# First stage of a four-layer kernel: the states of the selective scan taken in pairs

### Which function is being tuned?

```python
xc = silu(conv1d_b + causal_conv(xs, conv1d_w))       # xs, z = split(tn @ in_w + in_b)
dbc = xc @ xproj_w
dt = softplus(dbc[..., :R] @ dt_w + dt_b)
Bm = dbc[..., R:R + N]
Cm = dbc[..., R + N:]
dA = exp(dt[..., None] * A)
dBx = dt[..., None] * Bm[:, :, None, :] * xc[..., None]
def step(h, inp):
    dA_t, dBx_t, C_t = inp
    h = dA_t * h + dBx_t
    return (h, einsum('bdn,bn->bd', h, C_t))
_, ys = scan(step, h0, (dA, dBx, Cm))
y = (ys + xc * D_ssm) * silu(z)
out = y @ out_w + out_b
```

### What was edited?

The states are taken two at a time. One VectorE product covers two PSUM banks and now writes to SBUF (`u`); one scan covers both states, 512 + 1 + 512 columns, where dA is zero in the middle column and `u` holds there the second state's carried value, so that the scan starts anew. That value is put there by a new ScalarE instruction for each pair (`carry`). The banks of B are released by the product instead of by the scan. One GpSimd instruction weighs both states. The decays run 4 states ahead instead of 3. On TensorE the sums, the taps of the convolution and the projection come one or two steps later; on VectorE `gated` comes ahead of the scan of the third pair. The large SBUF area is 32 columns wider.

```diff
     NB = 4
-    LEAD = 3
+    LEAD = 4
+    NP = NS // 2
+    SEG = CH + 1
+    PAIR = 2 * SEG - 1
     KEEP = G.KEEP
...
                                                    xnc[:].rearrange("p a f -> p (a f)")))
-        XF = G.X[:].rearrange("p b f -> p (b f)")
-
-        def slots(first, n):
-            return XF[:, first * HW:first * HW + n * CH].rearrange("p (n t) -> p n t", t=CH)
-        dA, hc, h, Cb = slots(2, NDA), slots(3, NHC), slots(4, NS), slots(6, NS)
+        u = sb("m_u", [P, 2, 2 * SEG])
+
+        def slots(first, n, width):
+            return G.ROOM[:, first:first + n * width].rearrange("p (n t) -> p n t", t=width)
+        at_hc = KEEP * HW + NDA * SEG
+        at_h = at_hc + NHC * CH
+        dA, hc = slots(KEEP * HW, NDA // 2, 2 * SEG), slots(at_hc, NHC, CH)
+        h, Cb = slots(at_h, NP, 2 * SEG), slots(at_h + NS * SEG, NS, CH)
+
+        def halves(pair):
+            return pair.rearrange("p (s t) -> p s t", t=SEG)[:, :, 0:CH]
         pf = [ctx.enter_context(nc.psum_tensor(f"m_pf{i}", [P, CH], F32)) for i in range(2)]
...
 
-        s.B, s.dA, s.U, s.S, s.HC, s.sum = (sem(n) for n in ("B", "dA", "U", "S", "HC", "sum"))
+        s.B, s.dA, s.U, s.S, s.HC, s.sum = (sem(n) for n in ("B", "dA", "U_pair", "S_pair", "HC_pair", "sum"))
+        s.carry = sem("carry")
         s.norm, s.xn, s.c_out = sem("norm"), sem("xn"), sem("c_out")
...
         TWO_AHEAD = ("norm", "halo", "centre", "variance", "deviation", "normalise")
-        CONV_AT = {7: 1, 8: 1, 10: 1, 11: 1, 13: 1, 15: 1}
-        SUM_AT = {4: (0, 1), 6: (2, 3), 7: (4, 5), 8: (6,), 9: (7,), 10: (8,), 11: (9,), 12: (10,), 13: (11,), 14: (12,),
-                  15: (13,)}
-        LATE_SUM_AT = {0: 14, 1: 15}
+        CONV_AT = {8: 1, 9: 1, 11: 1, 12: 1, 14: 1, 15: 1}
+        SUM_AT = {6: (0, 1), 7: (2, 3), 8: (4, 5), 9: (6,), 10: (7,), 11: (8,), 12: (9,), 13: (10,), 14: (11,), 15: (12,)}
+        LATE_SUM_AT = {0: 13, 1: 14, 2: 15}
 
...
                 after(pool, s.c_out, g)
-                after(pool, s.HC, NS * (g - 1) + 7)
+                after(pool, s.HC, NP * (g - 1) + 3)
                 pool.tensor_tensor(bcs[32:64, par, :], bcf[32:64, par, :], bcs[32:64, par, :].bitcast(F32),
...
                 after(pool, s.xc, g)
-                after(pool, s.U, 16 * g - 16, 1)
+                after(pool, s.U, NP * g - NP, 1)
                 pool.tensor_tensor(dtx[:, par, :], dt[:, par, :], xc[:, par, :], ALU.mult).then_inc(s.dtx, 1)
...
                     for q in range(4):
-                        after(sp, s.HC, NS * g + 4 * q + 3, NS)
+                        after(sp, s.HC, NP * g + 2 * q + 1, NP)
                         sp.dma_start(Cb[:, 4 * q:4 * q + 4, :].rearrange("p n t -> p (n t)"),
...
                 def sum_state(g, n):
-                    after(pe, s.HC, NS * g + n)
+                    after(pe, s.HC, NP * g + n // 2)
                     if n == 0:
...
                         after(pe, s.blo, g)
-                    after(pe, s.S, NS * g + n, NB)
+                    after(pe, s.U, NP * g + n // 2, NB // 2)
                     pe.matmul(pB[:, n % NB, :], T.pick[:, n:n + 1].to_broadcast([P, P]), bcs[:, par, :],
...
                             sum_state(g - 1, LATE_SUM_AT[n])
-                        if prev and n == 3:
+                        if prev and n == 5:
                             project_out(g - 1, c - 1)
...
                 after(act, s.border, 0)
+                for j in range(NDA // 2):
+                    act.activation(dA[:, j, CH:SEG], T.zero[:, 0:1], ACT.Copy)
 
...
                 def decay(g, n, par):
-                    m = NS * g + n
                     if n == 0:
                         after(act, s.dt, g)
-                    after(act, s.S, m, NDA)
-                    act.activation(dA[:, n % NDA, :], dt[:, par, :], ACT.Exp, scale=T.A[:, n:n + 1]).then_inc(s.dA, 1)
+                    after(act, s.S, NP * g + n // 2, NDA // 2)
+                    act.activation(halves(dA[:, n // 2 % (NDA // 2), :])[:, n % 2, :], dt[:, par, :], ACT.Exp,
+                                   scale=T.A[:, n:n + 1]).then_inc(s.dA, 1)
+
+                def carry(g, c, j):
+                    after(act, s.S, NP * g + j, 2)
+                    act.activation(u[:, j % 2, CH:SEG], T.zero[:, 0:1] if c == 0 else h[:, j, PAIR - 1:PAIR],
+                                   ACT.Copy).then_inc(s.carry, 1)
 
...
                     for n in range(NS):
+                        if n % 2 == 0:
+                            carry(g, c, n // 2)
                         if n < NS - LEAD:
...
                             decay(g + 1, n + LEAD - NS, 1 - c % 2)
-                        if n == 3:
+                        if n == 4:
                             direct_term(g, c)
-                        if prev and n == 4:
+                        if prev and n == 6:
                             result(*prev)
...
             def _(pool):
-                def weigh(g, n):
-                    m = NS * g + n
-                    after(pool, s.S, m)
-                    if n % 4 == 0:
-                        pool.wait_ge(s.C[n // 4], 16 * g + 16)
-                    after(pool, s.sum, m, NHC)
-                    pool.tensor_tensor(hc[:, n % NHC, :], h[:, n, :], Cb[:, n, :], ALU.mult).then_inc(s.HC, 1)
+                def weigh(g, j):
+                    after(pool, s.S, NP * g + j)
+                    if j % 2 == 0:
+                        pool.wait_ge(s.C[j // 2], 16 * g + 16)
+                    after(pool, s.sum, NS * g + 2 * j + 1, NHC)
+                    first = 2 * j % NHC
+                    pool.tensor_tensor(hc[:, first:first + 2, :], halves(h[:, j, :]), Cb[:, 2 * j:2 * j + 2, :],
+                                       ALU.mult).then_inc(s.HC, 1)
 
...
                     for n in range(NS):
-                        weigh(g, n)
-                        if prev and n == 6:
+                        if n % 2 == 1:
+                            weigh(g, n // 2)
+                        if prev and n == 8:
                             result(*prev)
...
                 def chunk(g, b, c, prev, parts_ahead):
-                    def product(n):
-                        m = NS * g + n
-                        after(dve, s.B, m)
-                        if n == 0:
+                    def product(j):
+                        after(dve, s.B, NS * g + 2 * j + 1)
+                        if j == 0:
                             after(dve, s.dtx, g)
-                        dve.tensor_tensor(pB[:, n % NB, :], dtx[:, c % 2, :], pB[:, n % NB, :], ALU.mult).then_inc(s.U, 1)
+                        after(dve, s.S, NP * g + j, 2)
+                        first = 2 * j % NB
+                        dve.tensor_tensor(halves(u[:, j % 2, :]), dtx[:, c % 2:c % 2 + 1, :].to_broadcast([P, 2, CH]),
+                                          pB[:, first:first + 2, :], ALU.mult).then_inc(s.U, 1)
                     product(0)
-                    for n in range(NS):
-                        m = NS * g + n
-                        if n + 1 < NS:
-                            product(n + 1)
-                        after(dve, s.U, m)
-                        after(dve, s.dA, m)
-                        if n % 4 == 0:
-                            after(dve, s.HC, m + 3, NS)
-                        dve.tensor_tensor_scan(h[:, n, :], dA[:, n % NDA, :], pB[:, n % NB, :],
-                                               T.zero[:, 0:1] if c == 0 else h[:, n, CH - 1:CH],
+                    for j in range(NP):
+                        if j + 1 < NP:
+                            product(j + 1)
+                        if prev and j == 2:
+                            gated(*prev[0::2])
+                        after(dve, s.U, NP * g + j)
+                        after(dve, s.dA, NS * g + 2 * j + 1)
+                        after(dve, s.carry, NP * g + j)
+                        after(dve, s.HC, NP * g + j, NP)
+                        dve.tensor_tensor_scan(h[:, j, 0:PAIR], dA[:, j % (NDA // 2), 0:PAIR], u[:, j % 2, 0:PAIR],
+                                               T.zero[:, 0:1] if c == 0 else h[:, j, CH - 1:CH],
                                                ALU.mult, ALU.add).then_inc(s.S, 1)
-                        if prev and n == 2:
-                            gated(*prev[0::2])
 
...
             return ctx.enter_context(nc.sbuf_tensor(name, shape, dt))
-        G.X = sb("X", [P, B, HW])
+        G.ROOM = sb("X", [P, B * HW + 32])
+        G.X = G.ROOM[:, 0:B * HW].rearrange("p (b f) -> p b f", b=B)
         G.stats = sb("stats", [P, B, NCH, 6])
...
```

### What does the profiler show before the change?

How to read it: one execution, slowest core, us unless ns; L and a number is a source line. 1 busy time by engine, 2 the same in 40 slices (tenths; PEclk the granted TensorE clock), 3 DMA queues, 4 the chain that set the end, 5 groups by cost and what they waited for, 6 DMA issues and landing times. The chain is left out here.

```text
span 6982.6 us, 91527 instructions
## 1 busy us (share of the span) xinstructions
PE 5733.7 (82%) x21659; PEld 3235.8 (46%) x21659; DVE 5302.5 (76%) x12779; ACT 3572.5 (51%) x7357; POOL 4109.3 (59%) x3880
## 2 busy tenths in 40 slices
PE   5999999999998999999999777767677767676542
PEld 2444444444446888888886333333333333333221
DVE  6999999999995555566665577777878787777767
ACT  4878888887875531122221444444545454544433
POOL 4999999999891000010000377777777777777773
PEclk9999999999999999999999988889898988888665
DMA  5455444444442000010000577777878787878777
GB/s 194 169 181 181 167 172 164 172 165 171 169 172 102 3 4 0 0 50 0 0 0 6 170 246 240 237 241 230 253 222 261 220 264 209 267 219 250 223 209 286
DMA packets 325623, 1132.63 MB, mean 162 GB/s; under 512 B 58859, under 2 KB 59901, under 8 KB 283300
## 3 DMA queue, kind: packets, MB, share of 16 engines
q0 software_dynamic: 188224, 629.56, 30.5%
q1 hardware_dynamic: 136948, 498.69, 19.8%
HBM read 997.72 MB, written 130.29 MB: 162 GB/s over the span
## 5 line engine op out<-in xcount | busy, mean ns | idle before, releaser
L1276 POOL DMA_INDIRECT d_ring<-corner_table,d_idx_now x2304 | 2209.6, 959 | 895.4 <-issue 814.4
L980 POOL TENSOR_TENSOR X<-X 128x512 f32<-128x512 f32 x1024 | 1288.6, 1274 | 172.1 <-DVE X L1018 155.2
L1322 ACT ACTIVATE d_mix<-d_ring,d_w_now 128x128 f32<-128x128 f32 x2304 | 735.4, 390 | 1215.1 <-DMA d_ring<-corner_table,d_idx_now 1150.5
L1474 PE MATMUL d_ps_s<-small,d_mix 128*128 128x128 f32 x2304 | 443.8, 324 | 927.2 <-DVE d_mix L1646 923.2
L281 PE MATMUL prop_ps<-prop_parts,prop_w_hi 128*128 128x496 f32 (+2 forms) x4536 | 1141.1, 396 | 0.0
L1018 DVE TENSOR_TENSOR_SCAN X<-X,m_pB 128x512 f32<-128x512 f32 x896 | 1134.9, 1272 | 0.0
L874 PE MATMUL m_pY<-X,small 128*128 128x512 f32 x2048 | 1040.6, 605 | 90.2 <-POOL X L980 89.8
L1646 DVE SCALAR_TENSOR_TENSOR d_acc<-d_ring,d_w_now,d_mix 128x128 f32<-128x128 f32 x2304 | 663.5, 356 | 561.9 <-ACT d_mix L1322 543.4
L1474 PEld LDWEIGHTS d_ps_s<-small,d_mix 128*128 128x128 f32 x2304 | 291.2, 162 | 1449.4 <-DVE d_mix L1646 824.0
L281 PEld LDWEIGHTS prop_ps<-prop_parts,prop_w_hi 128*128 128x128 f32 x4536 | 818.0, 189 | 161.9
L225 ACT ACTIVATE prop_parts<-X 128x256 fp32r (+1 forms) x512 | 276.6, 541 | 1176.6 <-DVE X L309 1176.0
(11 more groups left out here) (232 smaller groups left out, 7868.1 us busy)
## 6 DMA issues: line engine op xcount, KB each, us to landing
X<-c_scratch SPq DMA_DIRECT2D x256, 1024.0 KB, 4.9
corner_table<-d_tT SPq DMA_DIRECT2D x248, 256.0 KB, 3.8
d_ring<-corner_table,d_idx_now POOLq DMA_INDIRECT x2304
X<-in_x SPq DMA_DIRECT2D x8, 2048.0 KB, 15.5
m_res<-in_x SPq DMA_DIRECT2D x64, 256.0 KB, 4.5
x_scratch<-m_res SPq DMA_DIRECT2D x64, 256.0 KB, 2.1
x_scratch<-X SPq DMA_DIRECT2D x8, 2048.0 KB, 8.6
b_x<-x_scratch POOLq DMA_DIRECT2D x16, 1024.0 KB, 11.9
```

Source lines behind the costliest of these rows:

```text
L980: pool.tensor_tensor(hc[:, n % NHC, :], h[:, n, :], Cb[:, n, :], ALU.mult).then_inc(s.HC, 1)
L1276: pool.indirect_dma_start(out=ring[:, m % RING, :], out_offset=None, in_=flat, in_offset=bass.IndirectOffsetOnAxis(ap=idx_now[:, c % 2, m: ...
L1322: r0 = act.activation(R[:, k % 3, t, :], ring[:, m % RING, 0:P], ACT.Copy, scale=w_now[:, c % 2, 4 * m:4 * m + 1])
L1474: turned = pe.transpose(ps_s[k % 3][:, t, :], R[:, k % 3, t, :], G.ident)
```

### How fast was the old version?

| | before |
|---|---|
| time, median of 3 runs | 6987.4 us (6981.59 to 6988.43) |
| profiled execution: time, span | 6984.48 us, 6982.6 us |
| busy share of the span | TensorE 82%, VectorE 76%, GpSimd 59%, ScalarE 51% |
| 1000 to 1500 us, inside the first stage: busy | TensorE 476.59, VectorE 464.56, GpSimd 453.86, ScalarE 402.50 us |

### What happened to the run time?

Run time went up by 12.5%.

The kernel after takes 7861.6 us (median of 8 runs, 7858.61 to 7866.16), the kernel before in the same series 6988.77 us (8 runs). The ratio is 1.125, 95% interval 1.1238 to 1.1263: 873 us more.

The account below looks back on a forecast made before the run. VectorE was taken to set the first stage's pace: 27.6 us of own work plus 6.5 us of waits make 34.1 us a chunk, 2.7 more than before, times 64 chunks 173 us; hence 7160 us, range 6920 to 7270.

Parts of the forecast that it names:

- the price of what goes and stays: VectorE, first stage: a pair's product and scan take 3.37 instead of 3.54 us, a chunk saves about 1.35 us.
- a release of PSUM banks: On the way to a faster kernel: banks released earlier, with the moved sums, absorb the coarser steps; waits stay near 1.9 us.
- Coarser hand-overs: First stage: waiting for whole pairs, among banks, GpSimd's weighing, carries and TensorE, brings some 6.5 us of waits a chunk.
- ahead of the second product: VectorE, start of a chunk: a pair's second product waits about 2 us for its bank before the first scan can start.
- the 3.9 us: Before the change, the bank of state 3 was filled only 3.9 us after the next chunk's first product had started.
- TensorE's sums and projection bunch later: TensorE, first stage: sums and projection crowd together later in the chunk; no size of its own given.
- The carries hold VectorE up: Eight carries lie in ScalarE's ordered list, each ahead of its scan, so VectorE is delayed; no size of its own.
- ScalarE's long parts: Long work in ScalarE's ordered list, said to hold up VectorE directly through the carries; no size of its own.
- The gating's wait of 1.44 us: VectorE, first stage: the wait of 1.44 us at the gating should mostly go.
- The way to a faster kernel: Strongest opposite case: waits stay near 1.9 us, a chunk takes 29.5 us, time 6866 us; faster by over 0.2% had chance 0.24.

### Why was the prediction wrong?

Forecast were 7160 us, measured 7861.6.

**The main cause of the slowdown: the scan's second input moved from PSUM to SBUF, and since then scan and GpSimd exclude each other.** With that move alone in the kernel before, single states and all, the kernel took 7813.5 us, 826 of the 873 us that the change costs. With the kernel after and its scan replaced by a VectorE reduction of about the same length with one SBUF input, it took 7349.1 us, 513 us less; with two moves on TensorE added to both (its projection one step later, the banks of B filled one state earlier), the pair differed by 608 us (7772.2 and 7164.6). 826 us and the 361 us that the reduction leaves are more than 873: the two losses do not add up, and which waits they share was not worked out.

The clock granted to TensorE fell too, from 1.00 to 0.89 of its upper level in the stretch read, in the kernel after and in the kernel before with the product in SBUF. What that adds was not separated. Through the banks that TensorE fills it is not the main loss: in the kernel after with the two moves on TensorE the clock is 0.89 as well, VectorE has no wait for a bank left there, and the time is still 7772.2 us.

**The step that failed** is the price of what goes and stays: a pair's product and scan at 3.37 us and GpSimd's operations as before, hence 27.6 us a chunk of VectorE's own work and 6.5 us of waits. Measured in 500 us were 33.6 us of VectorE's records and 11.4 us of waits a chunk, 45.0 in all. The product's price held (1.14 us from start to start, 1.12 forecast). The scan was priced at 2.25 us from start to start, from single scans with one input in PSUM. With nobody in its way it has the record of 2.35 us that fits this price; the mean record was 3.01. Four of GpSimd's seven other operations in a chunk took 3.07 to 3.26 us, not 1.27. The diff says it in one word: the product now writes `u`, a tile in SBUF. The prediction read it as a release of PSUM banks and did not ask who else reads SBUF meanwhile. The Trainium skill, page "SBUF — State Buffer", section "Who interferes with whom", states that a VectorE instruction with two SBUF inputs contends with a GpSimd instruction that reads SBUF. The trace agrees: a blocked GpSimd operation ends 1.05 to 1.07 us after the scan's end.

**Coarser hand-overs cost time: right, but mis-sized.** Forecast were 6.5 us of waits and 34.1 us a chunk, 2.7 us more than before. With the exclusion taken away a chunk took 37.1 us (229 VectorE instructions in 500 us, 17 a chunk), 5.7 us more; 361 us in all, not 173. The wait for the banks of B was indeed the largest, 8.8 us a chunk, but it was expected in one place, ahead of the second product (about 2 us). It was there too, 1.59 us in the chunk read; 2.66 and 2.97 us stood ahead of the fifth and the seventh. And the 3.9 us after which the prediction has the bank of the fourth state filled are when that matmul starts; its record is 0.80 us long, so it ends after 4.7.

**What made that wait was seen in part.** That TensorE's sums and projection bunch later was said, but not that TensorE would stand still before the projection, waiting for the gating that the change moved behind the fourth product (2.64 us where the trace with the reduction shows it). With the projection one step later, or the banks filled one state earlier, 7349 us fell to 7173 and 7174 us; with both to 7165, against the kernel before no further than with one (ratios 1.026).

**The carries hold VectorE up: right, but not by what was named.** Named were ScalarE's long parts. In the kernel after, VectorE waits 4.3 us in each chunk for the last pair's carry, which stands in ScalarE's list behind the next chunk's first decays, and ScalarE itself stands idle there (6.84 us in the chunk read) for dt, which GpSimd finishes late. With the reduction and both moves on TensorE, the carries are VectorE's largest wait (70.8 us in 500): about 2.9 us once a chunk by the same order behind dt, and shorter ones of 0.7 to 1.3 us, in the chunks read, behind ScalarE's own work.

**The gating's wait of 1.44 us would go: right**; VectorE waits for the sum no more, and TensorE waits for the gating instead.

**The direction was right, for the smaller of two reasons**, the coarser hand-overs; the larger was not seen. The way to a faster kernel, 29.5 us a chunk, would have needed pairs without either loss; even with the reduction and both moves a chunk took 34.1 us.

### What carries over to other kernels?

Before a VectorE instruction with two tensor inputs has its second input moved from PSUM to SBUF, look at what GpSimd does meanwhile: here that one move cost 826 us, 12.9 us a chunk, where merging the instructions was counted to save 1.35 us a chunk. In a trace, equal instructions of one engine with two durations (1.27 and 3.26 us) are the sign; compare their ends with those of the other engine. And when hand-overs are made coarser, look for the engine in between that now waits or is waited for: here, with the exclusion taken away, filling TensorE's banks one state earlier, or moving one wait in its list one step later, each took some 175 us off, and the two together no more.

### What did the runs show that was not expected?

- A blocked instruction's record starts before its turn: scans of 2.35 us undisturbed were recorded with 2.68 to 4.38 us, and all of the disturbed ones shown end 2.14 to 2.16 us after the GpSimd operation in front of them.
- Fewer partitions did not shorten the wait: a GpSimd operation on 32 partitions was recorded with 3.07 us, those on 128 with 3.12 to 3.27.
- A VectorE reduction that reads one SBUF tile twice through a repeated axis ran beside GpSimd without any of this: 2.28 us in the mean, and softplus's first step, 512 columns on GpSimd, at 1.28.
- GpSimd's weighing of 1024 columns took 2.00 to 2.37 us, where two of 512 started 1.23 us apart: some 0.1 to 0.5 us less for each pair.
